# Embedding gathers with and without a bound on the row number

### What is the reference?

```python
# NT, V, E = 26, 6250, 90; L1, L2, L3 = 1024, 512, 256
emb = emb_tables[jnp.arange(NT)[None, :], categorical_input]
x = jnp.concatenate([emb.reshape(emb.shape[0], -1), numerical_input], axis=1)
h = _bn(jax.nn.relu(x @ w1.T + b1), g1, be1)
h = _bn(jax.nn.relu(h @ w2.T + b2), g2, be2)
h = h @ w3.T + b3
xc = x
for i in range(3):
    s = xc @ cross_alphas[i]
    xc = xc * s[:, None] + cross_bias[i] + xc
z = _bn(jnp.concatenate([xc, h], axis=1), bn_g, bn_b)
return jax.nn.sigmoid(z @ wf.T + bf)
```

### What does the change do?

Each gather is given the number of the last row of all tables, 26 x 6250 - 1 = 162499, as `bounds_check`, and `oob_is_err=False`. A row number above the bound is then left out, with nothing copied for it and no error reported. Before, no bound was given and `oob_is_err` stood at its default, true.

```diff
                     nc.gpsimd.indirect_dma_start(
                         nat[:, s, f * E:(f + 1) * E], None, table_rows,
                         bass.IndirectOffsetOnAxis(ap=index[:, t, f:f + 1], axis=0),
+                        bounds_check=NT * V - 1, oob_is_err=False,
                     ).then_inc(s_gath[s] if f < NA else s_rest_in[s], 16)
```

### What did one profiled run look like?

The page is one execution under the profiler, slowest core; times in us unless marked ns, Lnnn a source line. Parts: engine busy times, 40 slices in busy tenths (PEclk is TensorE's granted clock), DMA queues, the critical chain, the costliest instruction groups (busy, mean ns, idle before and its releaser), DMA issues.

```text
span 687.6 us, 21713 instructions
## 1 busy us (share of the span) xinstructions
PE 629.0 (91%) x9486; PEld 566.8 (82%) x9486; DVE 480.0 (70%) x1386; ACT 306.1 (45%) x516; POOL 429.1 (62%) x439
## 2 busy tenths in 40 slices
PE   0049898999999999999999999999899999999997
PEld 0039897999999999999999999999899985544447
DVE  5779365757683856667486947557675788979894
ACT  0069353436434643554465346425443553434521
POOL 6777777777777777777777777777774000323360
PEclk9998999999999999999999999999999999999996
DMA  8973444454554545364544544545433058575730
GB/s 282 402 211 38 108 66 110 42 138 68 111 101 78 135 47 139 40 140 70 109 71 50 133 104 77 113 70 112 70 42 55 33 208 327 193 262 221 273 166 3
DMA packets 26082, 86.29 MB, mean 125 GB/s; under 512 B 10081, under 2 KB 10500, under 8 KB 21508
## 3 DMA queue, kind: packets, MB, share of 16 engines
q0 software_dynamic: 13312, 19.20, 25.3%
q1 hardware_dynamic: 12676, 65.72, 24.7%
HBM read 59.45 MB, written 25.43 MB: 123 GB/s over the span
## 4 chain that ended last, share of the span: by engine, by line
PE 70%; POOL 14%; issue 5%; DVE 5%; DMA 4%; ACT 1%; SPq 0%; DVEq 0%; ACTq 0%
PE acc L1218 16%; PE acc L1220 16%; PE acc L1219 16%; POOL nat L444 14%; DMA arena<-w1t 4%; PE yb L1286 4%; PE tp L1241 3%; PE tp L1218 2%; PE tp L1220 2%; PE tp L1219 2%; PE side L1249 1%; DVE mx_w L696 1%; PE side L1248 1%; PE acc L1297 1%; DVE spread L890 1%
## 5 line engine op out<-in xcount | busy, mean ns | idle before, releaser
L444 POOL DMA_INDIRECT nat<-table,index x416 | 395.3, 950 | 129.0 <-issue 126.2
L1218 PE MATMUL acc<-xT_sb,arena 128*128 128x128 f16 x2304 | 405.7, 220 | 7.8 <-DVE xT_sb L766 4.6
L1220 PE MATMUL acc<-xT_sb,arena 128*128 128x128 f16 x2304 | 405.9, 220 | 0.0
L1219 PE MATMUL acc<-xT_sb,arena 128*128 128x128 f16 x2304 | 405.8, 220 | 0.0
L1218 PEld LDWEIGHTS acc<-xT_sb,arena 128*128 128x128 f16 x2304 | 229.4, 100 | 9.7 <-DVE arena L774 5.4
L1219 PEld LDWEIGHTS acc<-xT_sb,arena 128*128 128x128 f16 x2304 | 226.7, 98 | 1.9
L1220 PEld LDWEIGHTS acc<-xT_sb,arena 128*128 128x128 f16 x2304 | 226.8, 98 | 0.0
L500 ACT ACTIVATE arena<-acc,vec_sb,iv_h 128x128 f32<-128x128 f32 x128 | 57.7, 457 | 176.4 <-PE acc L1298 174.6
L836 DVE SCALAR_TENSOR_TENSOR yb<-spread,vec_sb,yb 128x256 f32<-128x256 f32 x304 | 126.3, 480 | 3.1 <-DVE iv_hp L781 1.6
L452 POOL TENSOR_TENSOR arena<-arena 128x512 f16<-128x512 f32 x16 | 26.5, 1658 | 108.9 <-ACT arena L640 108.9
L699 DVE TENSOR_SCALAR bound<-tiny 128x1 f32<-128x1 f32 x38 | 5.9, 156 | 112.2 <-PE tiny L1304 91.1
(11 more groups left out here) (298 smaller groups left out, 886.5 us busy)
## 6 DMA issues: line engine op xcount, KB each, us to landing
x_spill<-nat SPq DMA_DIRECT2D x10, 1176.5 KB, 5.8
arena<-w1t SPq DMA_DIRECT2D x4, 2048.0 KB, 18.9
h_spill<-arena SPq DMA_DIRECT2D x16, 512.0 KB, 3.9
nat<-table,index POOLq DMA_INDIRECT x416, 3.5
arena<-h_spill SPq DMA_DIRECT2D x3, 2048.0 KB, 8.1
xt_spill<-xT_sb SPq DMA_DIRECT2D x4, 1216.0 KB
nat<-xt_spill SPq DMA_DIRECT2D x4, 1216.0 KB, 7.0
w_raw<-x_spill SPq DMA_DIRECT2D x4, 1176.5 KB, 5.5
```

The costliest lines, as they stand in the source:

```text
L444: nc.gpsimd.indirect_dma_start(nat[:, s, f * E:(f + 1) * E], None, table_rows, bass.IndirectOffsetOnAxis(ap=index[:, t, f:f + 1], axis=0), ...
L1218: mm(out, w(0), x(0), start=first, stop=False)
L1219: mm(out, w(0), x(1), start=False, stop=False)
L1220: return mm(out, w(1), x(0), start=False, stop=last)
```

### How long did it take before?

| what | value |
|---|---|
| time, median of 3 runs | 690.8 us (690.64 to 690.91) |
| time of the profiled execution | 689.76 us |
| span of its profile | 687.6 us |
| TensorE (PE) busy | 629.0 us (91%) |
| GpSimd (POOL) busy | 429.1 us (62%) |
| VectorE (DVE) busy | 480.0 us (70%) |
| ScalarE (ACT) busy | 306.1 us (45%) |
| mean granted clock of TensorE | 0.982 |
| queue of the gathers: packets, bytes | 13312, 19.20 MB |
| gathers in the chain that ended last | 14% of the span |

### Did it help?

Slower: a run takes 4.2% more time than it did.

| | before | after |
|---|---|---|
| time, median of 3 runs | 690.8 us | 720.19 us (719.89 to 720.26) |
| span of the profile | 687.6 us | 717.8 us |
| start of the last gather | 524.6 us | 554.6 us |
| bytes of the gathers | 19.20 MB | 19.20 MB |

The ratio is 1.0424, with a 95% interval of 1.0404 to 1.0445: the kernel became 29.4 us slower. As many gathers move as many bytes as before. What changed is how long GpSimd is held by each.

What follows compares the result with a forecast made beforehand. The prediction took GpSimd's gathers, without slack, to bound the kernel until the last lands, with 159 us after that independent of them. It added 416 x 0.019 = 7.9 us to 690.8 us, forecasting 698 us, range 687.5 to 714 us.

Steps and rivals of the forecast that it cites:

- Every nanosecond on a gather reaches the end: GpSimd's gathers: no slack ahead of them, so any added time is paid 416 times in full; 1 ns each is 0.42 us.
- The price of the comparison: Inside each gather on GpSimd: an estimated 2% of 0.944 us, 19 ns, 416 times, adding 7.9 us; slower had chance 0.49.
- dearer case: Inside each gather on GpSimd: a comparison costing 50 ns would give 712 us.
- One pace for all gathers: GpSimd's gathers: one every 1.249 us at its own pace, with one added price multiplied by 416.
- Setting the register: GpSimd, for the gathers' bound: a register to set, which no row prices; the estimate was 19 ns a gather.
- The strongest: Gathers: comparison made anyway, dropping the report shortens each; TensorE regains at most 3.88 us, giving 687 us; faster had chance 0.15.
- The case of no change: Gathers: same work with another number, pace holding to 3 ns a gather, time staying at 690.8 us; chance 0.36 within 0.2%.

### Why was the prediction wrong in size and right in direction?

**Main cause.** Giving a gather a bound holds GpSimd 0.056 us longer, 1.000 us in place of 0.944 us (0.997 us in three other kernels with the same bound). GpSimd's gathers have no slack, so 415 steps from one start to the next, each 0.055 us longer, delay the last gather by 22.8 us. Another 6.5 us come from six gathers that fall out of step with VectorE and take 2.09 us each, and 0.8 us from a later start. The kernel took 720.19 us against 690.8 us. With the flag for leaving out given alone, and no bound, it took 690.44 us beside 690.07 us for the kernel before; with the bound but the report kept it took 724.59 us beside 689.83 us. So the bound is the cause, and the flag makes it slightly cheaper.

**Every nanosecond on a gather reaches the end: right.** The prediction took GpSimd to have waited only 0.3 us for a free buffer, and the 159 us behind the last landing not to depend on the gathers. That tail measured 159.4 us after and 159.2 us before. With the bound on 338 of the 416 gathers, from the fourth tile on, the kernel took 18.4 us more; 338 x 0.055 = 18.6 us.

**The price of the comparison, put at 2% of a gather or 19 ns: wrong, and the step that failed.** The forecast of 698 us was 690.8 us and this one term, 416 x 0.019 = 7.9 us. It measured 56 ns, or 6%: 22.8 us on the kernel in place of 7.9 us. No row of the profile stood behind the 2%. The prediction named 50 ns as a dearer case, at 712 us, but priced its main case at under half of that.

**One pace for all gathers: wrong, and the reason why even the range, up to 714 us, was passed.** The sum multiplied one price by 416. The pace alone would have given 690.8 + 22.8 = 713.6 us, just inside. From 55 to 72 us, however, VectorE runs 14 instructions without a pause, each with two inputs from SBUF, the on-chip memory that GpSimd reads too. Before, one of them started for each gather, both every 1.25 us. After, one started every 1.196 us and a gather only at every second one, every 2.39 us: six gathers in a row lasted 1.09 us longer than plain ones. The row of the gathers before had a sign that their time is not all their own, a longest one of 1.747 us beside a median of 0.944 us, which the prediction passed over. With the bound taken from the second tile's 26 gathers alone, the kernel took 711.96 us, 21.9 us more than the kernel before beside it, and no gather exceeded 1.75 us: 29.4 - 21.9 = 7.5 us were won. In the traces these 26 gathers take 6.8 us less, 5.4 us more than they earn by their pace. The long gathers stand in all three traces in which that tile's gathers have the bound, and in none of the other five, the kernel before among them.

The Trainium skill, SBUF — State Buffer, section "Who interferes with whom", says that a VectorE instruction with two SBUF inputs contends with a GpSimd instruction that reads SBUF. The trace agrees in kind: these VectorE instructions read two arrays in SBUF, the gather reads its row numbers there, and its duration went from 1.00 to 2.09 us. A gather of the kernel before that started while such an instruction ran ended 0.83 us after it, one of the long gathers of the kernel after 0.87 us after the one it had started in, so the wait looks like one for that instruction's end. Why gathers with a bound lose their turn, where those without kept it, is not settled by these runs: none had plain gathers at the slower pace, or gathers with a bound at the old one, so it can be the pace or the bound itself.

**Setting the register: lumped with the comparison, and at most 1.2 us.** The estimate of 19 ns was for both together. With the register set once for all gathers the kernel took 719.36 us and a gather 0.997 us, so 415 of the 416 register instructions were worth at most 3 ns each, or 1.2 us in all, and probably nothing: with the bound on only some tiles and the register set for each, a gather with the bound also took 0.997 us. They take 29 ns each, but the gap between gathers stayed at 0.305 us, and the last of them ran 15.9 us ahead of the last gather.

**The rivals.** The strongest was that the comparison is made in any case and that dropping the report shortens each gather. With the flag alone, a gather stayed at 0.944 us, so nothing is saved where no bound is given. With a bound, dropping the report does save 10 ns (1.010 to 1.000 us), but a bound costs more than that. The case of no change fell with the gather's median.

**What stays open.** The runs show that a bound lengthens the gather itself, not its issue. That it is the comparison of 128 numbers, and not another part of the longer way through GpSimd's program, is inferred. The Trainium skill, DMA: Bandwidth & Descriptors, section "SWDGE vs HWDGE vs iDMA", has GpSimd compute the descriptors in software, which fits a price in the instruction's own duration. Whether leaving rows out costs more when rows really are beyond the bound was not tried, as no index here is.

### What carries over to other kernels?

Where GpSimd issues one gather after another and the first consumer waits for them, a bound on the row number is work inside each gather: here 0.056 us on 0.944 us, times 416. The row numbers were already clamped on VectorE, so the bound bought nothing; where one is needed, giving it with the rows left out was 10 ns cheaper than with the report. When a change alters the pace of such a stream, look for a neighbour that keeps step with it: in the old profile that showed as VectorE instructions started every 1.25 us beside gathers every 1.248 us, and losing the step cost 6.5 us.

### What was not expected of the hardware?

- The gathers and VectorE's instructions keep step at one to one (1.25 us) or at two to one (2.39 us). With a bound, which made a plain gather 0.056 us longer, six gathers went from the first to the second and lost 1.14 us each, twenty times as much. VectorE gained by it: 16.94 us for its 14 instructions in place of 17.45 us.
- A register instruction ahead of each gather is all but free: with 416 of them in the kernel after the gap stayed at 0.305 us, and with 415 taken out a gather took 0.997 us, as it did in two kernels that had kept theirs.
- A bound with the report costs 10 ns a gather more than a bound with rows left out, 724.59 us against 720.19 us for the kernel, though no row is ever beyond it.
